# Two of a block's four copies of pair sums moved from ScalarE to VectorE

### Which function is being tuned?

```
x0 = stack of tbl_f[ids[:, f]]                                   # (1024, 39, 16)
x1 = einsum("hjk,bjd,bkd->bhd", W0, x0, x0) + b0                  # (1024, 128, 16)
x2 = einsum("hjk,bjd,bkd->bhd", W1, x0, x1) + b1
x3 = einsum("hjk,bjd,bkd->bhd", W2, x0, x2) + b2
z  = concat(x1.sum(-1), x2.sum(-1), x3.sum(-1), dense_ctx)        # (1024, 400)
y  = relu(relu(z @ W_top1 + b_top1) @ W_top2 + b_top2) @ W_top3
```

### What does the change do?

ScalarE copied all four strips: 0 and 1 behind step 1, 2 and 3 behind step 3 of block n. Now ScalarE copies strips 0 and 1 where it did, and VectorE strips 2 and 3 (`ps_misc` and `ps_top`), behind its terms of step 1, with a semaphore of their own. For the last but one block the copies move to VectorE in the same way (behind step 14 of the last block); for the last one VectorE made these two already. TensorE's waits follow.

```diff
--- before.py
+++ after.py
@@ -234,7 +234,7 @@
         s_h1out = sem("h1_stored")
         s_h2 = sem("h2_done")
         s_h2out = sem("h2_stored")
-        s_lastcopy = sem("last_sums_copied")
+        s_p2vec = sem("pair_sums_stored_by_vector")
         s_halved = sem("last_terms_halved")
         s_h1part = sem("last_h1_parts_done")
         s_y = sem("y_done")
@@ -290,9 +290,9 @@
             return (pair_sums[:, :, col:col + BLOCK].rearrange("p j (t a b) -> p a t b j", t=TILES, a=STRIPS)[:, strip],
                     sum_banks(n)[strip][:, 0:TILES * SUM_COLS].rearrange("p (t b j) -> p t b j", t=TILES, j=NP2))
 
-        def sums_count(n, strips=STRIPS):
-
-            return STRIPS * n + strips
+        def sums_count(n, strips=2):
+
+            return 2 * n + strips
 
         def shifted_count(k):
 
@@ -598,7 +598,8 @@
                 act.activation(z_top[:, 0, :], z0[:], ACT.Identity, bias=bias0_sum[:]).then_inc(s_ztop, 1)
 
             def store_z1(g):
-                act.wait_ge(s_p2out, sums_count(BLOCKS * g + BLOCKS - 1, STRIPS if g + 1 < GROUPS else 2))
+                act.wait_ge(s_p2out, sums_count(BLOCKS * g + BLOCKS - 1))
+                act.wait_ge(s_p2vec, sums_count(BLOCKS * g + BLOCKS - 1))
                 act.activation(z_top[:, 1, :], pair_sums[:, NF, :], ACT.Copy).then_inc(s_ztop, 1)
 
             def store_z2(g):
@@ -674,12 +675,8 @@
                         high(n + 1, HIGH_AT[s])
                     if s == 1 and n >= 2:
                         store_sums(n - 2, (0, 1))
-                    if s == 3 and n >= 2:
-                        store_sums(n - 2, (2, 3))
                     if s == LAST_SUMS_AT + 2 and not more:
                         store_sums(n - 1, (0, 1))
-                    if s == LAST_SUMS_AT + 4 and not more:
-                        store_sums(n - 1, (2, 3))
                     if s == X0T_AT + 1 and more:
                         store_x0t(n + 1)
                     if s == 16 and more:
@@ -698,7 +695,6 @@
                         if blk == 2 and s == 7:
                             store_y(g - 1)
             store_sums(NB - 1, (0, 1))
-            act.wait_ge(s_lastcopy, 2)
             store_z1(GROUPS - 1)
             store_z2(GROUPS - 1)
             store_last_h1()
@@ -767,9 +763,10 @@
                             scalar=x0_t[n % 2][:, 2 * p + q, j:j + 1], in1=bias1[:] if begin else total,
                             op0=ALU.mult, op1=ALU.add).then_inc(s_acc, 1)
 
-            def store_last_sums(a):
-                dve.wait_ge(s_p2, NB)
-                dve.tensor_copy(*copied_sums(NB - 1, a)).then_inc(s_lastcopy, 1)
+            def store_sums(n):
+                dve.wait_ge(s_p2, n + 1)
+                for a in (2, 3):
+                    dve.tensor_copy(*copied_sums(n, a)).then_inc(s_p2vec, 1)
 
             dve.memset(w0_raw[96:P, :, :], 0.0).then_inc(s_w0zero, 1)
             dve.memset(w0_mirror[96:P, :, :], 0.0).then_inc(s_w0zero, 1)
@@ -810,6 +807,10 @@
                     p, c = divmod(s, CHUNKS)
                     if c in DVE_CHUNKS:
                         add_terms(n, p, c)
+                    if s == 1 and n >= 2:
+                        store_sums(n - 2)
+                    if s == LAST_SUMS_AT + 1 and not more:
+                        store_sums(n - 1)
                     if not more:
                         if s in HALVE_AT:
                             for q in range(2):
@@ -824,8 +825,7 @@
                         sum_x1(n + 1)
                     if s == 19 and n + 2 < NB:
                         product(n + 2, 0)
-            for a in (2, 3):
-                store_last_sums(a)
+            store_sums(NB - 1)
 
         @block.tensor
         def _(pe):
@@ -913,6 +913,7 @@
                 pe.wait_ge(s_x0t, min(n + 3, NB))
                 if n:
                     pe.wait_ge(s_p2out, sums_count(n - 1))
+                    pe.wait_ge(s_p2vec, sums_count(n - 1))
                 g, blk = divmod(n + 2, BLOCKS)
                 if n + 2 < NB and blk == 2 and g:
                     pe.wait_ge(s_h2out, 2 * g)
@@ -928,11 +929,8 @@
 
             def z2(g, js):
                 if js[0] == 0:
-                    if g + 1 < GROUPS:
-                        pe.wait_ge(s_p2out, sums_count(BLOCKS * g + BLOCKS - 1))
-                    else:
-                        pe.wait_ge(s_p2out, sums_count(NB - 1, 2))
-                        pe.wait_ge(s_lastcopy, 2)
+                    pe.wait_ge(s_p2out, sums_count(BLOCKS * g + BLOCKS - 1))
+                    pe.wait_ge(s_p2vec, sums_count(BLOCKS * g + BLOCKS - 1))
                 for j in js:
                     ins = pe.matmul(ps_top[:, 0:GROUP], w2[:, j, :], pair_sums[:, j, :], start=(j == 0),
                                     stop=(j == NF - 1))
@@ -1050,7 +1048,7 @@
                         sum_pairs(n - 1)
                     if s == X0T_AT and more:
                         if n >= 2:
-                            pe.wait_ge(s_p2out, sums_count(n - 2))
+                            pe.wait_ge(s_p2vec, sums_count(n - 2))
                         turn_x0t(n + 1)
                     if g:
                         if blk == 1 and s in Z2_AT:
```

### Where does the old version spend its time?

How to read it: one execution, slowest core, us unless ns; L and a number is a source line. 1 busy time by engine, 2 the same in 40 slices (tenths; PEclk the granted TensorE clock), 3 DMA queues, 4 the chain that set the end, 5 groups by cost and what they waited for, 6 DMA issues and landing times.

```text
span 1278.9 us, 24088 instructions
## 1 busy us (share of the span) xinstructions
PE 1225.0 (96%) x6899; PEld 1010.7 (79%) x6899; DVE 1019.6 (80%) x2971; ACT 944.4 (74%) x3077; POOL 938.1 (73%) x978
## 2 busy tenths in 40 slices
PE   1679999999999999999999999999999999999998
PEld 0457888888888888788887888888877888888877
DVE  2169999958998699977899589976999778995873
ACT  3157888858887688867888588876888678885883
POOL 6776999958998588967899588985899445552471
PEclk9789999999999999999999999999999999999999
DMA  6256866675666566657555755665666575554350
GB/s 234 45 131 137 165 131 133 131 152 119 133 141 127 122 140 142 141 99 156 121 126 126 152 124 126 139 128 122 139 141 140 98 154 124 131 128 108 73 109 2
DMA packets 126767, 162.77 MB, mean 127 GB/s; under 512 B 74918, under 2 KB 81318, under 8 KB 125423
## 3 DMA queue, kind: packets, MB, share of 16 engines
q0 software_dynamic: 28128, 85.16, 37.3%
q1 hardware_dynamic: 98150, 75.57, 21.5%
q10 hardware_dynamic: 356, 0.50, 0.2%
HBM read 72.39 MB, written 3.87 MB: 60 GB/s over the span
## 4 chain that ended last, share of the span: by engine, by line
PE 90%; POOL 3%; DVE 3%; issue 2%; SPq 1%; ACTq 1%; DMA 1%; ACT 0%; DVEq 0%
PE part L894 23%; PE part L898 22%; PE part L895 22%; PE ps_top L937 5%; PE ps_x L872 4%; PE ps_x L869 3%; PE ps_x L870 3%; POOL gathered L422 3%; PE part L904 2%; DVE terms L765 2%; PE ps_top L949 1%; PE ps_top L1000 1%; PE ps_misc L854 1%; DVE prods_lo L728 1%; ACTq L550 1%
## 5 line engine op out<-in xcount | busy, mean ns | idle before, releaser
L589 ACT ACTIVATE terms<-part,x_t 128x128 f32<-128x128 f32 x2560 | 697.3, 390 | 221.3 <-PE part L898 210.6
L765 DVE SCALAR_TENSOR_TENSOR terms<-part,x_t,terms 128x128 f32<-128x128 f32 x2304 | 634.8, 342 | 151.6 <-PE part L898 149.1
L894 PE MATMUL part<-w_hi,x_hi 128*128 128x512 f32 (+1 forms) x1280 | 511.0, 399 | 5.9 <-DVE terms L765 4.4
L898 PE MATMUL part<-w_hi,x_lo 128*128 128x512 f32 (+1 forms) x1280 | 497.9, 389 | 0.0
L895 PE MATMUL part<-w_lo,x_hi 128*128 128x512 f32 (+1 forms) x1280 | 497.5, 389 | 0.0
L422 POOL DMA_INDIRECT gathered<-in_tbl,ids x312 | 363.8, 1166 | 74.8 <-issue 64.2
L894 PEld LDWEIGHTS part<-w_hi,x_hi 128*128 128x128 f32 x1280 | 241.0, 188 | 69.2 <-DVE terms L765 12.0
L898 PEld LDWEIGHTS part<-w_hi,x_lo 128*128 128x128 f32 x1280 | 240.9, 188 | 52.3 <-DVE x_lo L733 0.3
L895 PEld LDWEIGHTS part<-w_lo,x_hi 128*128 128x128 f32 x1280 | 241.8, 189 | 46.2
L443 POOL TENSOR_TENSOR terms<-terms 128x640 f32<-128x640 f32 x126 | 197.0, 1575 | 83.0 <-DVE prods L719 72.8
L719 DVE TENSOR_TENSOR prods<-x_shifted,x 128x512 f32<-128x512 f32 (+1 forms) x224 | 168.9, 754 | 12.6 <-DMA x_shifted<-x 6.9
(11 more groups left out here) (93 smaller groups left out, 953.7 us busy)
## 6 DMA issues: line engine op xcount, KB each, us to landing
terms<-terms POOLq DMA_DIRECT2D x126, 640.0 KB, 5.9
x_shifted<-x_rows SPq DMA_DIRECT2D x589, 78.0 KB
x<-x_rows SPq DMA_DIRECT2D x21, 312.0 KB
gathered<-in_tbl,ids POOLq DMA_INDIRECT x312, 2.3
x_shifted<-x_rows SPq DMA_DIRECT2D x155, 22.0 KB
x_rows<-gathered SPq DMA_DIRECT2D x77, 40.0 KB
pair_sums<-in_w SPq DMA_DIRECT2D x1, 2496.0 KB, 9.2
w<-in_w SPq DMA_DIRECT2D x1, 2496.0 KB
```

The source lines that it names most:

```text
L589: ins = act.activation(terms[p][q][:, unit(i), :], part[:, k * H:(k + 1) * H], ACT.Copy, scale=x0_t[n % 2][:, 2 * p + q, j:j + 1])
L765: dve.scalar_tensor_tensor(out=total, in0=part_of(n, p, c, q)[:, k * H:(k + 1) * H], scalar=x0_t[n % 2][:, 2 * p + q, j:j + 1], in1=bias1[ ...
L894: pe.matmul(out, hi, w1_hi[:, f, :], start=True, stop=False)
L898: pe.matmul(out, lo, w1_hi[:, f, :], start=False, stop=True).then_inc(s_part, 1)
```

### How fast was the old version?

| | us |
|---|---|
| median of 3 runs (lowest, highest) | 1281.75 (1280.56, 1282.87) |
| the profiled execution's own time | 1280.66 |
| its span, first to last instruction | 1278.9 |
| TensorE matmuls busy | 1225.0 (96%) |
| VectorE busy | 1019.6 (80%) |
| ScalarE busy | 944.4 (74%) |
| GpSimd busy | 938.1 (73%) |

### Faster or slower?

The kernel now needs 1.7% more time.

| | before | after |
|---|---|---|
| median, us | 1281.06 | 1303.0 |
| lowest to highest of 5 runs, us | 1280.55 to 1282.87 | 1301.77 to 1304.79 |
| span of the profiled execution, us | 1278.9 | 1300.0 |

The ratio after to before is 1.0174, with a 95% interval of 1.0163 to 1.0186: 22 us slower. The medians here are of runs on one chip, side by side.

A forecast was written before the change was run, and what follows sets the result against it. TensorE was taken to bound the kernel. To 1281.75 us came 22 us (29 x 0.7 = 20 us of TensorE stands, 2 us for lengthened VectorE operations): 1304 us, 8 times in 10 between 1294 and 1313 us.

The forecast's parts named there:

- main term: TensorE stands about 0.7 us for the first low half in 29 blocks, third to last but one: 20 us.
- second term: Between two groups' tower work, lengthened VectorE operations sometimes stop TensorE again, as VectorE has little room: 2 us added.
- TensorE bounds, ScalarE is off the path: Between two groups' tower work TensorE is busy all 37.00 us, ScalarE 31.63 us; work taken from ScalarE gives nothing back.
- The copies hold VectorE for 1.2 us a block: Behind VectorE's step 1 terms, two copies in a row take about 0.56 + 0.65 = 1.2 us in each block.
- The low half had 0.5 us to spare: First low half ends 600.03 us, its matmul starts 600.52 us; with 1.2 us ahead it comes 0.7 us late.
- VectorE's little room: Between two groups' tower work VectorE reaches 34.61 + 1.3 of 37 us, so its lengthened operations sometimes stop TensorE: 2 us.
- The last block, forecast as unchanged: The end of the last block was taken as unchanged, adding nothing to the sum.
- The strongest counter-case: Copies fall into VectorE's step 1 waits, freer ScalarE removes today's few stops: 1281 us; chance of same time 0.05.

### Why was the prediction right?

The forecast was 1304 us (1294 to 1313) for a kernel of 1281.75 us, and the kernel took 1303.0 us, 22 us more than the kernel before beside it. The main cause is the one forecast: two copies stand ahead of the first low half in VectorE's order (the low-order part of the next block's layer 0 products, which VectorE makes and TensorE reads), and TensorE now stands for that low half in 29 blocks, 0.60 to 0.72 us each by the starts of its matmuls, 20 us in all. The sum held in its main term; its second term, 2 us more, had the wrong cause and came out by luck. The steps, one by one:

1. *TensorE bounds, ScalarE is off the path, so its relief gives nothing.* Right: with the moved copies taken from ScalarE and made by nobody (but for two of 62) the kernel took 1280.73 us against 1281.27 us, ratio 0.9999 (0.9987 to 1.0010).

2. *The copies hold VectorE for 1.2 us a block.* Right: 1.14 us from the start of the first to the start of the low half behind them. The estimate came from the same two copies at the end of the kernel before, which start 0.56 us apart. It is the distance of starts that counts: the records of 0.7 us overlap. The Trainium skill, page "VectorE: DVE Perf Modes", section "The TRN2 errata — SBUF-src ops pay a fixed extra latency per instruction", has 120 + elements / mode factor cycles at 0.96 GHz for PSUM to SBUF: with a factor of 1 an estimate by it is (120 + 320) / 0.96 = 458 ns for one copy. The measured 0.57 us from start to start is longer, and the measurement decides.

3. *The low half had 0.5 us to spare, so it comes 0.7 us late, 29 times.* Right, and the best tested step: in the kernel before, the low half lay ready for 0.48 to 0.63 us in each of the 29 blocks, and now it is 0.93 us instead of 0.24 us from the matmul before it to the one that reads it. With only one copy moved, 0.56 us against the margin, the stand is 0.12 us and the kernel takes 1286.76 us: half of the work, a quarter of the price. TensorE did nothing else meanwhile, though matmuls of layer 1 with filled operands were next in its list. (The Trainium skill, page "TensorE: Matmul & The Clock Gate", section "Step-by-step: what each phase is for", says that matmuls stay in program order and only weight loads are pulled ahead; the trace agrees, for the next layer 1 matmul starts 0.33 us behind the one that stood.)

4. *A stand is over when the late operand is there.* This was left unsaid, and it missed a part. Behind each stand the next matmul comes 0.33 to 0.35 us later instead of 0.23, and in the second bank of step 5 one comes 0.32 us later. The loads of the weights show why. Here are two of the kernel before, then four of the changed kernel:

```profile
600.29 0.19 PEld L872 LDWEIGHTS ps_x<-prods_lo,w_hi 117*128 117x128 f32 x1
600.52 0.19 PEld L894 LDWEIGHTS part<-w_hi,x_hi 128*128 128x128 f32 x1
...
609.55 0.19 PEld L872 LDWEIGHTS ps_x<-prods_lo,w_hi 117*128 117x128 f32 x1 [0.97 <-DVE prods_lo L724]
609.66 0.19 PEld L894 LDWEIGHTS part<-w_hi,x_hi 128*128 128x128 f32 x1
...
611.96 0.19 PEld L894 LDWEIGHTS part<-w_hi,x_hi 128*128 128x128 f32 x1 [0.25 <-DVE terms L761]
612.07 0.19 PEld L895 LDWEIGHTS part<-w_lo,x_hi 128*128 128x128 f32 x1
```

   Before, the weights of L872 are loaded from 600.29, 0.23 us ahead of their matmul at 600.52, and the next load starts together with that matmul. After, the load too waits for the low half: it starts at 609.55, its matmul at 609.56, the next load at 609.66 and the next matmul at 609.89, again 0.23 us behind its load. So the lead of the loads is lost and costs 0.10 us. At 611.96 the same happens for a bank that VectorE's terms free just in time: the load is held up for 0.25 us, its matmul starts on time at 611.98, and the next one is 0.09 us late. A block between towers becomes 33.40 to 34.29 us, not 0.7 us longer but 0.89. Taken over 25 of the 29 blocks the mean is 0.86 us, 0.17 us a block that the forecast did not have, about 4.8 us in 29 blocks.

5. *VectorE's little room will let its lengthened operations stop TensorE more often, 2 us more.* Wrong, in its sign. In the kernel before, four blocks (12, 16, 23, 24) lost 0.5 to 1.0 us late in the block to a low half that took long. This is the stop of block 16 in the trace of before, GpSimd, VectorE and TensorE:

```profile
676.86 1.57 POOL L443 TENSOR_TENSOR terms<-terms 128x640 f32<-128x640 f32 x1
...
677.40 1.59 DVE L728 TENSOR_TENSOR prods_lo<-prods,prods_hi 117x512 fp32r<-117x512 f32 x1
...
679.04 0.50 PE L872 MATMUL ps_x<-prods_lo,w_hi 117*128 117x512 f32 x1 [0.32 <-DVE prods_lo L728]
```

   In the changed kernel the same three, where TensorE finds the low half ready, 0.23 us behind the matmul before it:

```profile
686.75 1.58 POOL L443 TENSOR_TENSOR terms<-terms 128x640 f32<-128x640 f32 x1
...
688.04 0.84 DVE L724 TENSOR_TENSOR prods_lo<-prods,prods_hi 117x512 fp32r<-117x512 f32 x1
...
689.55 0.39 PE L872 MATMUL ps_x<-prods_lo,w_hi 117*128 117x512 f32 x1
```

   The low half is long where it runs together with GpSimd's addition of 128x640 elements, and the change shifted the two against each other: before it starts 0.54 us behind the start of the addition and overlaps it for 1.03 us, after it starts 1.29 us behind and overlaps it for 0.29 us. Between 150 and 1250 us ten low halves took more than 1.3 us in the kernel before, instead of 0.68, all with 0.95 us or more of such an overlap. The four longest of them (1.59 to 2.29 us) are the four stops. In the changed kernel one is left (1.47 us), and in three variants of it none or one: with one copy moved, with both put behind the low half and the next product, and with both put behind step 3. With the copies made by nobody there are twelve, and three of the four stops. So it is not ScalarE's relief that takes the stops away; they go where TensorE and VectorE run some tenths of a microsecond later against GpSimd. That the overlap is what lengthens the operation is read from these matches, and no run moved GpSimd's work alone.

   With the change the four blocks are 0.6 us longer together, against the 0.86 us each of the others: 2.8 us come back. In sum the stands cost 20 us, what follows them 4.8 us, and 2.8 us come back: 22.0 us. The forecast's 20 + 2 us was so near by luck in its second term. The last block, forecast as unchanged, is 0.4 us longer, and the profiled execution had a start that was 1.3 us shorter.

6. *The strongest counter-case: the copies fall into waits that VectorE has anyway.* VectorE does wait ahead of its step 1 terms, for 0.66 and 0.31 us, but the copies stand behind these terms, and the wait is for TensorE: it can't be used by what comes later in VectorE's own list. These two waits are there before and after alike, and none of the stand was made up. That today's few stops would go did come true, but not through ScalarE (step 5).

That VectorE simply had no room was the rival explanation. Against it stands the same work put later in VectorE's list, behind its work of step 3: 1289.94 us instead of 1303.0. What it costs there is seven stands before the third layer's sum, which wants the copies at once (7.2 us in all), and tenths of a microsecond at ring banks (the five PSUM banks that the partial products use in turn); seven blocks with the copies in them are not longer at all. But room is short in this sense: put only two operations later, behind the low half and the next product, the copies cost the same 22 us (1303.1 us), because TensorE then stands 0.79 us for the next thing that VectorE hands over, a ring bank emptied by the terms of step 3. Moving work within the first steps of a block changes which hand-over is late, not that one is.

### What carries over to other kernels?

When work is moved to an engine that is off the path on average, ask what it is put ahead of. Read for each of the next hand-overs to the bounding engine how long its result lies ready before it is used: operands, and also buffers that must be emptied; the first margin that is smaller than the added time sets the price, and it is paid once for each pass of the loop. Here half of the added time cost a quarter of the price (a third, if the 2.8 us of vanished stops, which both kernels had back, are left out: 8.3 against 24.8 us), and a place a few steps later took away more than half of it, so try the place before giving up on the move. Relief for an engine that nobody waits for was worth nothing here.

### What did the runs show of the hardware?

A stand of TensorE costs more than its length: the first matmul behind one that stood starts 0.33 to 0.35 us later instead of 0.23 us, with stands of 0.12, 0.69 and 0.79 us alike, at a granted clock of 1.00, the full 2.4 GHz, in these stretches. In the trace the weight load of the matmul that stands waits with it (609.55 for a matmul at 609.56), so the loads lose their lead of 0.23 us. A stand isn't even needed: where the load was held up for 0.25 us and its matmul came on time, the next one still came 0.32 us later. So many short stands are dearer than one of the same total length.

Stands of less than about 0.16 us have no bracket in the timeline, since a matmul's record (0.39 us) lasts longer than the distance to the next start (0.23 us): the 0.12 us of the run with one copy are seen in the starts alone.

VectorE's subtraction for a low half (117x512 or 128x512 elements), mostly 0.68 us, took 1.5 to 2.3 us in the ten cases of the kernel before in which it ran together with GpSimd's addition of 128x640 elements for 0.95 us or longer, and 0.84 us in one with 0.29 us of overlap.
